# Turning softmax blocks with one VectorE transpose and a trip through DRAM, in an fp32 cross-attention kernel

**Profile.** The page is one execution under the profiler, slowest core; times in us unless marked ns, Lnnn a source line. Parts: engine busy times, 40 slices in busy tenths (PEclk is TensorE's granted clock), DMA queues, the critical chain, the costliest instruction groups (busy, mean ns, idle before and its releaser), DMA issues.

```text
span 911.0 us, 14655 instructions
## 1 busy us (share of the span) xinstructions
PE 896.1 (98%) x5264; PEld 792.9 (87%) x5264; DVE 720.9 (79%) x1826; ACT 345.4 (38%) x905; POOL 106.1 (12%) x97
## 2 busy tenths in 40 slices
PE   6989999999999999999999999999999999999998
PEld 5879888888888888888888888888888888888997
DVE  5899877877787778877787778777887778797764
ACT  4444433333343434343333334343434333434222
POOL 1251110111001110111011100111011101110221
PEclk9999999999999999999999999999999999999999
DMA  8212111110111011110111011101111111010001
GB/s 294 93 49 74 38 38 47 53 47 23 52 46 52 25 50 46 52 35 34 52 46 52 23 52 46 52 24 45 52 46 39 36 53 47 26 53 5 12 35 47
DMA packets 20238, 45.36 MB, mean 50 GB/s; under 512 B 2288, under 2 KB 4464, under 8 KB 19952
## 3 DMA queue, kind: packets, MB, share of 16 engines
q1 hardware_dynamic: 20208, 44.97, 15.1%
HBM read 42.86 MB, written 2.10 MB: 49 GB/s over the span
## 4 chain that ended last, share of the span: by engine, by line
PE 90%; DVE 6%; issue 2%; DMA 1%; POOL 0%; ACT 0%; SPq 0%; POOLq 0%
PE ps_v L828 6%; PE ps_v L827 6%; PE ps_v L826 6%; PE ps_o L826 6%; PE ps_pv L941 6%; PE ps_q L827 6%; PE ps_q L826 6%; PE ps_k L827 6%; PE ps_k L826 6%; PE ps_q L828 6%; PE ps_k L828 6%; PE ps_o L827 6%; PE ps_o L828 6%; PE ps_s L895 6%; DVE probs_t L691 1%
## 5 line engine op out<-in xcount | busy, mean ns | idle before, releaser
L691 DVE STREAM_TRANSPOSE probs_t<-probs 32x128 f32<-32x128 f32 x960 | 290.2, 302 | 12.3
L512 ACT ACTIVATE probs<-probs,neg_max 128x128 f32<-128x128 f32 x256 | 99.8, 391 | 220.0 <-DVE neg_max L706 220.0
L342 POOL TENSOR_TENSOR bias_mask<-bias_sb,mask_neg 128x512 f32<-128x512 f32 x64 | 75.8, 1186 | 692.1 <-DVE probs L703 692.1
L826 PE MATMUL ps_v<-wv_hi,c_hi 128*128 128x256 f32 x512 | 145.6, 284 | 1.5 <-DVE wv_lo L573 1.5
L703 DVE TENSOR_TENSOR probs<-ps_s,bias_mask 128x512 f32<-128x512 f32 x64 | 44.3, 692 | 129.4 <-PE ps_s L895 129.2
L828 PE MATMUL ps_v<-wv_hi,c_lo 128*128 128x256 f32 x512 | 145.6, 284 | 0.0
L827 PE MATMUL ps_v<-wv_lo,c_hi 128*128 128x256 f32 x512 | 145.5, 284 | 0.0
L826 PE MATMUL ps_q<-x_hi,wqk_hi 128*128 128x512 f32 x252 | 103.4, 410 | 0.4 <-DVE wqk_lo L573 0.4
L826 PE MATMUL ps_k<-c_hi,wqk_hi 128*128 128x512 f32 x252 | 103.2, 410 | 0.0
L826 PEld LDWEIGHTS ps_v<-wv_hi,c_hi 128*128 128x128 f32 x512 | 98.8, 193 | 4.2 <-DVE wv_lo L573 1.9
L827 PEld LDWEIGHTS ps_v<-wv_lo,c_hi 128*128 128x128 f32 x512 | 98.8, 193 | 2.3
(11 more groups left out here) (158 smaller groups left out, 1521.1 us busy)
## 6 DMA issues: line engine op xcount, KB each, us to landing
raw<-wk SPq DMA_DIRECT2D x32, 256.0 KB, 2.9
raw<-wv SPq DMA_DIRECT2D x16, 512.0 KB, 3.3
raw<-wq SPq DMA_DIRECT2D x32, 256.0 KB, 2.6
raw<-wo SPq DMA_DIRECT2D x16, 512.0 KB, 3.4
resid<-x SPq DMA_DIRECT2D x2, 1024.0 KB, 10.6
bias_sb<-bias SPq DMA_DIRECT2D x16, 128.0 KB, 3.2
out<-resid SPq DMA_DIRECT2D x8, 256.0 KB, 2.0
v_sb<-ctx_t SPq DMA_DIRECT2D x4, 256.0 KB, 3.9
```

The source lines that it names most:

```text
L342: nc.gpsimd.tensor_tensor(bias_mask[:, j % 2], one, mask_neg[:, HALF * half:HALF * (half + 1), :], ALU.add).then_inc(bm_ready, 1)
L512: e = nc.scalar.activation(probs[:, j % 2, i, :], probs[:, j % 2, i, :], ACT.Exp, bias=neg_max[:, j % 2, i:i + 1], accum_out=row_sum[:, j ...
L691: t = nc.vector.transpose(to[k:k + SQUARE, :, q:q + SQUARE], pr[q:q + SQUARE, :, k:k + SQUARE])
L826: pe.matmul(o, lh, rh, start=(n == 0), stop=False)
```

**Starting point.**

| what | value |
|---|---|
| median of 3 runs | 912.41 us (910.52 to 912.5) |
| profiled execution's span | 911.0 us |
| TensorE matmuls busy | 896.1 us (98%) |
| VectorE busy | 720.9 us (79%) |
| transposes of the probabilities (L691) | 290.2 us in 960 |
| 128x512 add of scores and bias (L703), mean of one | 692 ns |
| ScalarE busy | 345.4 us (38%) |
| DMA queue of the data transfers, share of 16 engines | 15.1% |
| load of f_w, 1024 KB, issue to landing | 4.8 us |
| chain that ended last | PE 90%, DVE 6%, issue 2%, DMA 1% |

**Task.**

```python
h_q = (rmsnorm(x) @ w_q.T).reshape(b, lq, H, DH)
h_k = (kv @ w_k.T).reshape(b, lk, H, DH)
h_v = (kv @ w_v.T).reshape(b, lk, H, DH)
score = jnp.einsum('bqhd,bkhd->bhqk', h_q, h_k) + position_bias[None]
score = softmax(where(m, score, -inf), axis=-1)
score = jnp.where(m, score, 0.0)
attn = jnp.einsum('bhqk,bkhd->bqhd', score, h_v).reshape(b, lq, H * DH)
x = x + hidden + attn @ w_out.T
```

**Change tried.** In the first 15 groups VectorE makes one transpose for each block, which turns every 32x32 square in its own quadrant of partitions and writes `blocks_t`. SyncE then moves the squares to their quadrants through a DRAM scratch: four stores (one for each quadrant of 32 partitions, in pieces of 128 floats) and one load of the whole 128x512 tile into `probs_t`. `probs_v` reads `probs_t` in runs of 32 floats. SyncE's program is no longer a loop, and its four turns stand between its weight loads.

```diff
+        blocks_t = sb("blocks_t", [P, HALF * P], F32)
+        turn_room = nc.dram_tensor("turn_room", (2, P, HALF * P), F32, kind="Internal").ap()
...
+            def turn_squares(s, j):
+
+                if isinstance(s, int) and s >= BLOCKS - NB:
+                    return
+                room = turn_room[j % 2].rearrange("(k c) (q f) -> c k q f", c=SQUARE, f=P)
+                sp.wait_ge(blocks_turned, s + 1)
+                if not isinstance(s, int) or s > 1:
+                    sp.wait_ge(probs_turned, 16 * (s - 1))
+                for q in range(P // SQUARE):
+                    sp.dma_start(room[:, :, q, :], blocks_t[SQUARE * q:SQUARE * (q + 1), :].rearrange(
+                        "p (k f) -> p k f", f=P)).then_inc(blocks_out, 16)
+                sp.wait_ge(blocks_out, 64 * (s + 1))
+                if not isinstance(s, int) or s > 0:
+                    sp.wait_ge(pv_done, s)
+                sp.dma_start(probs_t[:, :], turn_room[j % 2]).then_inc(probs_turned, 16)
+
             def step(g, p):
 
+                s0 = NB * g
                 if exists(g + 2):
                     sp.wait_ge(w_lo_done[QK1], g + 2)
                     load(QK1, g + 2)
+                turn_squares(s0, 0)
                 if exists(g + 3):
                     sp.wait_ge(w_lo_done[WV], g + 3)
                     load(WV, g + 3)
                 if isinstance(g, int) and g == G - 2:
                     sp.wait_ge(w_lo_done[WV], G)
                     sp.dma_start(fq_raw, f_wq).then_inc(fq_in, 16)
+                turn_squares(s0 + 1, 1)
+                if isinstance(g, int) and g == G - 2:
                     sp.wait_ge(w_lo_done[QK0], G)
                     sp.wait_ge(w_lo_done[QK1], G)
                     sp.dma_start(fw_raw, f_w).then_inc(fw_in, 16)
                 if exists(g + 1):
                     sp.wait_ge(w_lo_done[WO], g + 1)
                     load(WO, g + 1)
+                turn_squares(s0 + 2, 2)
...
                     load(QK0, g + 3)
+                turn_squares(s0 + 3, 3)
...
-            per_group(sp, step)
+            for g in range(G):
+                step(g, g % 2)
...
                 dve.wait_ge(probs_ready, s + 1)
                 if not isinstance(s, int) or s > 0:
-                    dve.wait_ge(pv_done, s)
-                to = probs_t[:, :].rearrange("p (b q) -> p b q", b=HALF)
-                for q in range(0, P, SQUARE):
-                    for k in range(0, P, SQUARE):
-                        t = nc.vector.transpose(to[k:k + SQUARE, :, q:q + SQUARE], pr[q:q + SQUARE, :, k:k + SQUARE])
-                t.then_inc(probs_turned, 1)
+                    dve.wait_ge(blocks_out, 64 * s)
+                nc.vector.transpose(blocks_t[:, :].rearrange("p (k b q) -> p k b q", k=P // SQUARE, b=HALF),
+                                    pr.rearrange("p b (k c) -> p k b c", c=SQUARE)).then_inc(blocks_turned, 1)
...
+                from_blocks = not isinstance(s, int) or s <= BLOCKS - NB
+                turned = probs_t[:, :].rearrange("p (c b q) -> p c b q", c=P // SQUARE, b=HALF)
...
-                    pe.wait_ge(probs_turned, s)
+                    pe.wait_ge(probs_turned, 16 * s)
...
-                                  probs_t[:, P * i:P * (i + 1)], start=True, stop=True)
+                                  turned[:, :, i, :] if from_blocks else probs_t[:, P * i:P * (i + 1)],
+                                  start=True, stop=True)
...
-    nc = bacc.Bacc("TRN2", target_bir_lowering=False, num_devices=1)
+    nc = bacc.Bacc("TRN2", target_bir_lowering=False, num_devices=1, dynamic_dma_scratch_size=8192)
```

More of the change, by code:

```diff
@@ L194, in build @@
         probs_ready = sem("probs_ready")
+        blocks_turned = sem("blocks_turned")
+        blocks_out = sem("blocks_out")
         probs_turned = sem("probs_turned")
@@ L932, in probs_v @@
                 vp = p if j > 0 else 1 - p
-                if isinstance(s, int) and s > BLOCKS - NB:
+                from_blocks = not isinstance(s, int) or s <= BLOCKS - NB
+                turned = probs_t[:, :].rearrange("p (c b q) -> p c b q", c=P // SQUARE, b=HALF)
+                if not from_blocks:
                     pe.wait_ge(pt_copied, s - (BLOCKS - NB))
                 else:
-                    pe.wait_ge(probs_turned, s)
+                    pe.wait_ge(probs_turned, 16 * s)
                 pe.wait_ge(v_ready, s - jj + 1 + 2 * (jj // 2))
```

**After the run.** Run time went up by 0.97%.

The kernel with the change takes 920.88 us (median of 3 runs, 920.82 to 921.22) against 912.41 us before: 1.0097 times as long, 95% interval 1.0079 to 1.0115. The profiled execution has a span of 919.0 us against 911.0 us.

A forecast was written before the change was run, and what follows sets the result against it. TensorE was taken to bound the kernel, busy 896.1 us of the 911.0 us span. The sum was 912.4 + 3 (first group) + 4 (group 14), about 919 us, range 911 to 945.

The forecast's parts named there:

- The trip fits into a steady block: In steady blocks, transpose, four stores, load and semaphores take 7.6 us of 9.9 us available, with 2.3 us to spare.
- the sum's 0.5 us for semaphores: In the trip's chain of 7.6 us, some 0.5 us was allowed for semaphores.
- Group 14 loses 4 us as SyncE, in order, starts feed-forward loads behind the turns: In group 14, f_wq and f_w load only behind the turns of blocks 56 and 57; ScalarE waits for f_w: 4 us.
- Shorter blocks are too short for the trip: In the first group the trip doesn't fit, with less time still at the very first block: some 3 us lost.
- 7.2 us of slack: In the first group, 9.9 - 2.7 = 7.2 us are left for the trip, less at the very first block.
- The removed transposes are worth nothing: The 4.3 us taken from VectorE's transposes were no wait of TensorE, so nothing is gained.

**Why the prediction came out where it did.**

The change made the kernel slower, 912.41 to 920.88 us, and the forecast was 919 us. The main cause is at the two ends of the attention part: between marks in the two traces, the stretch around group 14 (the last but one of the 16 groups of blocks, where the feed-forward weights are loaded) lost 5.5 us and the first blocks 3.1 us, while 671 us of steady state lost 1.7 us. At the first block TensorE waits longer for the trip than it did for the transposes, and around group 14 SyncE, which makes the trip, starts the feed-forward loads too late. With VectorE's transposes put back at the two ends alone, and the trip through DRAM kept for 53 blocks, the kernel took 914.19 us, 1.0013 times the time before (0.9996 to 1.003).

- **The trip fits into a steady block: right.** The forecast summed 7.6 us for transpose, stores, load and semaphores; it was 6.5 us, of 0.70 for the transpose, 3.1 from the first store's issue to the load's issue (1.78 of it issuing), 2.7 for the load. No row stood behind the sum's 0.5 us for semaphores, and the trace shows no such time: the first store was issued 0.02 us after the transpose ended. TensorE never waited for the trip in the steady state.
- **Group 14 loses 4 us as SyncE, in order, starts feed-forward loads behind the turns: right mechanism, too small.** It was 5.5 us. With those loads put back ahead of the turns the stretch took 71.7 us, as before the change (71.9), and 77.4 with them behind. The sum counted the load of the weight f_w and left out that of f_a: ScalarE stood 5.3 us for f_w, where it hadn't waited before, and then 10.1 us for f_a instead of 3.2, as that load stood behind the next turn. How much of the 5.5 us is due to each isn't shown, as no run moves one alone. TensorE waited 3.0 us, was granted 0.53 of its clock in the next 3.6 us, and waited 2.4 us more.
- **Shorter blocks are too short for the trip: right for the very first block, wrong for the rest of the first group.** The forecast took 7.2 us of slack against 7.6 us there; the trip was 6.5 us, and the second and third blocks lost nothing. All of the 3.1 us but 0.1 arose at the first block: TensorE waited 3.5 us where it had waited 1.9 us, and its clock fell. Some eight k projections then started 0.43 us apart instead of 0.23 us, 1.6 us more. The size, 3 us, was right, by another split.
- **The removed transposes are worth nothing: wrong at the ends.** With one transpose and the move left out the kernel took 909.44 us (0.9968 of the time before, 0.9953 to 0.9982). Against a run with sixteen transposes by VectorE in the same layout the gain was 2.2 us in the head (from the first add of scores and bias to the fourth set of probs_v matmuls) and 2.1 us around group 14. There VectorE had hardly any time free before the change (it was busy 7.6 of the 8 us from 60 to 68 us and 29.19 of the 30 us from 790 to 820 us), and TensorE waited for its transposes, 1.9 us at the first block and 0.9 us in group 14. The trip gave the gain back, as it is longer than the transposes that it replaces (6.5 against 5.04 us): with it, and the feed-forward loads ahead of the turns, the head took 47.2 us and the stretch around group 14 71.7 us, where they took 41.9 and 69.9 us without it.
- **Left out of the sum: reading probs_t in runs of 32 floats.** Sets of probs_v matmuls stood 12.907 us apart instead of 12.873, and did so as well when VectorE wrote that layout itself and no trip was made: 1.7 us in all.
- **The nearness of the total is partly chance.** What the change does adds up to 3.1 + 1.7 + 5.5 = 10.4 us in the traces. The changed kernel's execution reached its first attention block 2.4 us earlier than that of before, in a part that holds no turn and in which the six traces differ by up to 3.6 us. In the trace of before TensorE's clock was granted 0.50 from 14 to 16 us, in that after 1.00. The two traces in which TensorE kept its full pace there (128x256 matmuls 0.12 us apart) came to the first block at 51.2 and 52.4 us, the four in which such matmuls stood 0.21 us apart for a while at 52.8 to 54.8 us. Such a spread shows within one kernel too: of ten executions with the trip kept for 53 blocks alone, five had a mean granted clock of 1.000 and took 912.55 to 914.02 us, and five had 0.998 and took 914.36 to 918.56 us.

On the clock, the Trainium skill (TensorE: Matmul & The Clock Gate, What's actually happening) says that a gate passes a part of the pulses by how busy the engine has been, with 1.2 and 2.4 GHz as the two levels. The trace agrees: granted 0.57 in the 4 us behind the wait of 3.5 us, and 0.53 in the 3.6 us behind that of 3.0 us.

On the trip, the Trainium skill (DMA: Bandwidth & Descriptors, Latency and other measured facts) puts the largest part of a transfer's fixed cost down to the receipt from the target memory. The trace has 1.8 us to landing for a store of 64 KB and 2.7 us for the load of 256 KB, and no run here splits them.

**What to carry to other kernels.**

A trip through DMA that replaces engine work must be set against the shortest interval it has to fit, at both ends of the loop and not only in its middle: here it cost nothing measurable in 53 steady blocks, and all but 1.7 us of the 10.4 us that the traces show was lost at the ends. Where one engine starts all transfers in order, look at each load that now stands behind a new wait and at who needs it first. And count a new layout's cost at its reader: TensorE, which had no time to spare, paid for it in every block.

**What the runs showed of the hardware that was not expected.**

- A moving operand of 128 floats read in four runs of 32 instead of in one piece made a block 34 ns longer (12.907 against 12.873 us). In the records the probs_v matmuls keep 274 ns; the first pass of the k projections behind them goes from 411 to 416 ns. Why it shows there stays open.
- A transpose of 128x512 floats on VectorE took 0.70 us, where sixteen of 32x128, which also put each square into its quadrant, took 5.04 us.
- A wait of TensorE could cost more than its length: behind 3.5 and 3.0 us of idling in the changed kernel the clock was at 1.2 GHz for some 3.5 us and cost about 1.6 us each time. Behind waits of 1.9 us (first block before the change), 2.4 us (group 14 after it) and 1.5 us (group 14, with the loads ahead of the turns) it didn't fall. The length of the wait alone doesn't tell: at the start of the kernel, behind a wait of 1.5 us for VectorE's split of a v weight, the granted clock was 0.50 from 13 to 16 us in the trace of before, and 1.00 in that with one transpose and no trip. TensorE's first matmuls behind these two waits:

```profile
12.15 0.39 PE L826 MATMUL ps_v<-wv_hi,c_hi 128*128 128x256 f32 x1 [1.47 <-DVE wv_lo L573]
```

```profile
12.45 0.38 PE L826 MATMUL ps_v<-wv_hi,c_hi 128*128 128x256 f32 x1 [1.48 <-DVE wv_lo L576]
```
